# A two-layer graph-attention kernel: x's first third rounded in two parts, one-hots in groups, a wide bias matmul, a split low part and a later bank

## The edit

There are five edits. The first third of x is transposed and rounded as two parts of 256 columns, which lie 1,024 PSUM columns apart; the first projection needs only the first part, the order of the passes over chunks 0 to 2 is changed, one warm-up matmul goes, and ScalarE rounds chunk 4 before it issues two loads. The one-hots of edge columns 20 to 31 are made plain by two VectorE operations instead of twelve, their weights move to the step rows, and the last four step rows read the numbers from PSUM. The bias matmul contracts over 128 rows instead of 33. conv2's low part of tile 1 is made as 512 and 256 columns. In the loop over the heads chunks 0 and 1 are both projected into the first two banks before either goes into the third.

```diff
-            input_hi(0)
+            for k, ready, done in ((0, x_first_ps, x_first_hi_done), (1, xT_ps, xT_hi_done)):
+                act.wait_ge(ready, 1)
+                act.activation(xT_hi[:, k, :], ps[:, x_first_at(k):x_first_at(k) + N], ACT.Copy).then_inc(done, 1)
...
             input_hi(2)
+            split_hi(act, FIRST_PHASE, 4, reused=False)
             load_att(0, b0_as1[0:1, :], b0_ad1[0:1, :], D, reused=False)
-            split_hi(act, FIRST_PHASE, 4, reused=False)
...
-                        at = XT_AT + k * N + i * P
+                        at = (XT_AT + k * N if b > 0 else x_first_at(k)) + i * P
                         last = pe.transpose(ps[:, at:at + P], x_sb[:, i, k * P:(k + 1) * P], ident[:, :])
+                    if k == 0:
+                        last.then_inc(x_first_ps, 1)
                 last.then_inc(xT_ps, 1)
             transpose_x(0)
-            keep_warm(2, PROJ + 2 * BANK)
+            keep_warm(1, ACC)
...
-                if c in (0, 2):
-                    pe.wait_ge(xT_hi_done, c // 2 + 1)
-                    chunk(FIRST_PHASE, c)
-                    for passes in (FIRST_TWO, LAST_ONE):
+                if c in (0, 1, 2):
+                    if c == 0:
+                        pe.wait_ge(x_first_hi_done, 1)
+                    else:
+                        pe.wait_ge(xT_hi_done, c // 2 + 1)
+                    pe.wait_ge(hi_done, c + 1)
+                    for passes in ((0,), LAST_ONE, (1,)) if c == 1 else ((0,), (1,), LAST_ONE):
                         if passes is LAST_ONE:
                             pe.wait_ge(xT_lo_done, c // 2 + 1)
+                        if passes == (1,):
+                            chunk(FIRST_PHASE, c)
...
-        BIAS_ROWS = 33
+        BIAS_ROWS = P
-                pe.matmul(ps[:, to:to + HW], bias_pick[0:BIAS_ROWS, :], bias_rows[part],
+                pe.matmul(ps[:, to:to + HW], bias_pick[:, :], bias_rows[part],
...
             def projection(h):
-                for c in range(CH):
-                    project_chunk(2 * h - 1, h, c, loop=True)
+                for c in (0, 1):
+                    chunk(2 * h - 1, c)
+                    project_tile(c, 0)
+                    project_tile(c, 1, piece=0)
+                pe.wait_ge(z_lo_done, 3 * h - 2)
+                for c in (0, 1):
+                    project_tile(c, 1, piece=1).then_inc(chunk_used, 1)
+                for c in range(2, CH):
+                    project_chunk(2 * h - 1, h, c)
...
+            def plain_hots(first, end):
+                at = (first % per_home) * 2 * N
+                home = hot_homes[first // per_home][:, at:at + (end - first) * 2 * N]
+                shape = [P, end - first, P]
+                dve.tensor_tensor(home.rearrange("p (t n) -> p t n", n=2 * N)[:, :, 0:P],
+                                  iota_ps[:, 1:1 + P].rearrange("p (t n) -> p t n", t=1).to_broadcast(shape),
+                                  row_of[:, first:end].rearrange("p (t n) -> p t n", n=1).to_broadcast(shape),
+                                  ALU.is_equal).then_inc(hot_done, 1)
...
-            def late_steps(first, end):
+            def late_steps(first, end, numbers=iota[:, :]):
                 for t in range(first, end):
-                    dve.tensor_scalar(step(t), iota[:, :], edges_f[:, 0, t:t + 1], -0.5, ALU.is_ge, ALU.add)\
-                       .then_inc(step_dve_done, 1)
+                    dve.tensor_scalar(step(t), numbers, edges_f[:, 0, t:t + 1], weight_of[:, t:t + 1],
+                                      ALU.is_lt if t >= BELOW_FROM else ALU.is_ge, ALU.mult).then_inc(step_dve_done, 1)
...
-            late_steps(ACT_STEPS + STEPS_EARLY, ET)
+            late_steps(ACT_STEPS + STEPS_EARLY, ET - STEPS_LAST)
             split_lo(dve, FIRST_PHASE, 3)
+            late_steps(ET - STEPS_LAST, ET, iota_ps)
             input_lo(2)
...
-            hots(0, ET)
+            hots(0, ACT_STEPS)
+            for first, end in PLAIN:
+                plain_hots(first, end)
...
+            dve.wait_ge(h_hi_part, 1)
+            dve.wait_ge(h_hi_done, before(A_CONV2) + 1)
             conv2_lo(0)
             weights_tile_lo(A_CONV2, 0)
             inverse_sums(A_CONV2)
-            conv2_lo(1)
+            dve.wait_ge(h_hi_part, NT)
+            conv2_lo(1, slice(N, D))
+            dve.wait_ge(h_hi_done, before(A_CONV2) + NT)
+            conv2_lo(1, slice(0, N))
```

More of the change, by code:

```diff
@@ L231, in build_gnn, with x_first_at @@
         STEPS_AT = T_AT + N - 1
+        def x_first_at(k):
+            return XT_AT + 2 * k * BANK
         COUNT_AT = S_AT + N
@@ L235, in build_gnn @@
         STEPS_EARLY = 5
+        STEPS_LAST = 4
+        BELOW_FROM = (ACT_STEPS + ET) // 2
+        PLAIN = ((ACT_STEPS, 24), (24, ET))
         PACK = 4096.0
@@ L256, in build_gnn @@
         xT_hi_done = sem("xT_hi_done")
+        x_first_ps = sem("x_first_ps")
+        x_first_hi_done = sem("x_first_hi_done")
         xT_lo_done = sem("xT_lo_done")
@@ L659, in _ @@
                 pool.memset(stats[:, n, :, 14:15], EPS * width).then_inc(eps_set, 1)
-            pool.memset(bias_pick[0:BIAS_ROWS, :].bitcast(F32), 0.0).then_inc(pick_set, 1)
+            pool.memset(bias_pick[:, :].bitcast(F32), 0.0).then_inc(pick_set, 1)
             pool.wait_ge(pick_set, 1)
@@ L1115, in pieces, with product @@
                 return ((0, BANK, 0), (BANK, D, BANK)) if i == 0 else ((0, N, D), (N, D, 2 * BANK))
-            def product(at, i, lhs_hi, lhs_lo, w_hi, w_lo, start, stop, bank2_wait=None, piece=None, passes=ALL):
+            def product(at, i, lhs_hi, lhs_lo, w_hi, w_lo, start, stop, piece=None, passes=ALL):
                 last = None
@@ L1123, in product @@
                     for lo, hi, to in pieces(i) if piece is None else pieces(i)[piece:piece + 1]:
-                        if to == 2 * BANK and n == 0 and bank2_wait is not None:
-                            pe.wait_ge(*bank2_wait)
                         last = pe.matmul(ps[:, at + to:at + to + hi - lo], a, b[:, lo:hi],
@@ L1142, in keep_warm, with project_tile, project_chunk @@
                     pe.matmul(ps[:, at:at + BANK], zeros[:, 0:P], zeros[:, :], start=True, stop=True)
-            def project_chunk(p, h, c, loop=False, at=PROJ, between=None):
+            def project_tile(c, i, at=PROJ, **more):
+                return product(at, i, node_tile(xT_hi, c, i), node_tile(xT_lo, c, i), slot_hi(c), slot_lo(c),
+                               c == 0, c == CH - 1, **more)
+            def project_chunk(p, h, c, at=PROJ, between=None):
                 chunk(p, c)
[L1147 to L1155, removed]
+                project_tile(c, 0, at)
+                if between is not None:
+                    between()
+                project_tile(c, 1, at).then_inc(chunk_used, 1)
             def accumulate(p, h, c, tiles=range(NT)):
@@ L1309, in count_edges @@
                 for t in range(ET):
-                    pe.wait_ge(hot_done, t + 1)
+                    pe.wait_ge(hot_done, t + 1 if t < ACT_STEPS else ACT_STEPS + sum(first <= t for first, _ in PLAIN))
                     if t < ACT_STEPS:
@@ L1459, in aggregate_conv2 @@
                     if i == 1:
-                        pe.wait_ge(h_lo0_done, before(A_CONV2) + NT)
+                        pe.wait_ge(h_lo0_done, before(A_CONV2) + NT + 1)
                     part(i, 0, pT_hi, h_hi, True, False)
@@ L1650, in input_lo @@
                 dve.wait_ge(xT_hi_done, b + 1)
-                dve.tensor_tensor(xT_lo[:, 2 * b:2 * b + 2, :].rearrange("p k n -> p (k n)"),
-                                  ps[:, XT_AT + b * BANK:XT_AT + (b + 1) * BANK],
-                                  xT_hi[:, 2 * b:2 * b + 2, :].rearrange("p k n -> p (k n)").bitcast(F32),
+                if b == 0:
+                    of = ps[:, XT_AT:XT_AT + 4 * BANK].rearrange("p (k n) -> p k n", k=2)[:, :, 0:N]
+                else:
+                    of = ps[:, XT_AT + b * BANK:XT_AT + (b + 1) * BANK].rearrange("p (k n) -> p k n", k=2)
+                dve.tensor_tensor(xT_lo[:, 2 * b:2 * b + 2, :], of, xT_hi[:, 2 * b:2 * b + 2, :].bitcast(F32),
                                   ALU.subtract).then_inc(xT_lo_done, 1)
@@ L1674, in _ @@
             dve.tensor_tensor(row_of[:, :], edges_f[:, 1, :], upper[:, :], ALU.subtract).then_inc(edges_split, 1)
-            for at, end, scale in ((0, ACT_STEPS, 1.0), (ACT_STEPS, ET, 2.0)):
+            for at, end, scale in ((0, ACT_STEPS, 1.0), (ACT_STEPS, BELOW_FROM, 2.0), (BELOW_FROM, ET, -2.0)):
                 dve.tensor_scalar(weight_of[:, at:end], upper[:, at:end], scale * (PACK + 1.0) / P, -scale,
                                   ALU.mult, ALU.add).then_inc(edges_split, 1)
-            def late_steps(first, end):
+            def late_steps(first, end, numbers=iota[:, :]):
                 for t in range(first, end):
-                    dve.tensor_scalar(step(t), iota[:, :], edges_f[:, 0, t:t + 1], -0.5, ALU.is_ge, ALU.add)\
```

(12 more changed lines are left out.)

## The computation

```
def gat_conv(x, src, dst, W, a_src, a_dst, b, heads, out_ch):      # block 0: 8 heads of 768, then 1 head of 768
    h = (x @ W).reshape(n, heads, out_ch)
    e = leaky_relu(alpha_src[src] + alpha_dst[dst], 0.2)           # alpha_* = sum over channels of h * a_*
    p = exp(e - segment_max(e, dst)[dst]);  alpha = p / segment_sum(p, dst)[dst]
    return segment_sum(h[src] * alpha[:, :, None], dst).reshape(n, heads * out_ch) + b
x = _layernorm(x + conv2(elu(conv1(x))))                           # block 0
h = relu(layer_norm(gat1(x), g1, be1)) + (x @ Wr1 + br1)           # block 1: 4 heads of 256
x = _layernorm(x + layer_norm(gat2(h), g2, be2) + (h @ Wr2 + br2))  # 1 head of 768
```

## Baseline

| | before |
|---|---|
| median of 3 runs (lowest, highest) | 355.96 us (355.89, 356.36) |
| profiled execution: its own time, its span | 355.77 us, 354.2 us |
| busy: TensorE, its weight loads | 346.7 us (98%), 298.0 us (84%) |
| busy: VectorE, ScalarE, GpSimd | 212.7 us (60%), 222.2 us (63%), 252.4 us (71%) |
| HBM read, mean rate | 64.94 MB, 186 GB/s |
| granted TensorE clock, mean | 0.999 of full speed |
| chain that ended last | PE 81%, DVE 4%, POOL 4%, issue 4%, ACT 3%, DMA 3% |

### Profiler output for the unedited kernel

The page is one execution under the profiler, slowest core; times in us unless marked ns, Lnnn a source line. Parts: engine busy times, 40 slices in busy tenths (PEclk is TensorE's granted clock), DMA queues, the critical chain, the costliest instruction groups (busy, mean ns, idle before and its releaser), DMA issues.

```text
span 354.2 us, 6084 instructions
## 1 busy us (share of the span) xinstructions
PE 346.7 (98%) x2055; PEld 298.0 (84%) x2057; DVE 212.7 (60%) x548; ACT 222.2 (63%) x388; POOL 252.4 (71%) x170
## 2 busy tenths in 40 slices
PE   7999999999999999999999999999999999999994
PEld 4888889889888988988898898899777888788883
DVE  4999883264536327344641824455797897944776
ACT  5997696547736754764775486478686775355601
POOL 2489669566693975869488396779958898597911
PEclk9999999999999999999999999999999999999999
DMA  8978957574746547565555657656463656246002
GB/s 240 324 289 245 394 191 231 204 219 146 252 130 224 178 123 237 151 206 175 181 185 164 207 161 263 195 163 178 133 215 128 220 183 177 91 152 203 2 0 89
DMA packets 24833, 65.95 MB, mean 186 GB/s; under 512 B 1984, under 2 KB 3056, under 8 KB 24816
## 3 DMA queue, kind: packets, MB, share of 16 engines
q1 hardware_dynamic: 21152, 55.81, 47.9%
q10 hardware_dynamic: 3664, 9.92, 9.9%
HBM read 64.94 MB, written 0.79 MB: 186 GB/s over the span
## 4 chain that ended last, share of the span: by engine, by line
PE 81%; DVE 4%; POOL 4%; issue 4%; ACT 3%; DMA 3%; DVEq 0%; ACTq 0%; SPq 0%; POOLq 0%
PE ps L1126 57%; PE ps L1498 10%; PE ps L1229 7%; POOL ring_lo L396 3%; PE ps L1562 2%; DMA raw<-in_L_gnn_W 1%; PE ps L1195 1%; DMA x_sb<-in_x 1%; ACT ring_hi L383 1%; PE ps L1180 1%; DVE stats L1947 1%; PE ps L1450 1%; PE ps L1258 1%; DVE ps L2178 1%; POOL x_sb L682 1%
## 5 line engine op out<-in xcount | busy, mean ns | idle before, releaser
L396 POOL TENSOR_TENSOR ring_lo<-raw,ring_hi 128x768 fp32r<-128x768 f32 x92 | 167.2, 1851 | 65.4 <-ACT ring_hi L383 65.3
L383 ACT ACTIVATE ring_hi<-raw 128x768 fp32r<-128x768 f32 x96 | 77.3, 840 | 35.1 <-PE ps L1126 29.4
L1126 PE MATMUL ps<-ring_hi,zT_hi 128*128 128x256 f32 (+1 forms) x256 | 69.8, 345 | 0.0
L1126 PE MATMUL ps<-ring_lo,zT_hi 128*128 128x256 f32 (+1 forms) x256 | 67.7, 338 | 0.0
L1126 PE MATMUL ps<-ring_hi,zT_lo 128*128 128x512 f32 (+1 forms) x256 | 67.2, 337 | 0.0
L412 POOL TENSOR_TENSOR ring_lo<-raw,ring_hi 128x512 fp32r<-128x512 f32 (+1 forms) x40 | 59.4, 1519 | 10.0 <-ACT ring_hi L405 9.9
L1715 DVE CUSTOM_DVE_ANT_0 e<-ps,att 128x768 f32<-128x768 f32 x36 | 32.5, 956 | 47.2 <-PE ps L1126 47.2
L1126 PE MATMUL ps<-ring_hi,xT_hi 128*128 128x512 f32 x192 | 51.3, 343 | 0.4 <-ACT xT_hi L780 0.3
L1126 PE MATMUL ps<-ring_lo,xT_hi 128*128 128x512 f32 x192 | 50.0, 336 | 0.0
L1126 PE MATMUL ps<-ring_hi,xT_lo 128*128 128x512 f32 x192 | 49.8, 337 | 0.0
L1126 PEld LDWEIGHTS ps<-ring_lo,zT_hi 128*128 128x128 f32 x256 | 43.2, 188 | 5.5
(11 more groups left out here) (202 smaller groups left out, 559.9 us busy)
## 6 DMA issues: line engine op xcount, KB each, us to landing
raw<-in_L_gnn_W SPq DMA_DIRECT2D x54, 768.0 KB, 4.5
raw<-in_L_gnn_Wr SPq DMA_DIRECT2D x8, 768.0 KB, 4.4
att<-in_L_gnn_a_src ACTq DMA_DIRECT2D x10, 384.0 KB, 3.8
att<-in_L_gnn_a_dst ACTq DMA_DIRECT2D x10, 384.0 KB, 4.8
raw<-in_L_gnn_W SPq DMA_DIRECT2D x4, 384.0 KB, 4.9
x_sb<-in_x SPq DMA_DIRECT2D x3, 256.0 KB, 4.6
rows_hc<-in_L_gnn_b SPq DMA_DIRECT2D x1, 512.0 KB, 7.7
rows_hc<-in_L_gnn_g SPq DMA_DIRECT2D x1, 512.0 KB, 8.4
```

What stands on the lines that cost most here:

```text
L383: eng.activation(slot_hi(c), raw_chunk(c), ACT.Copy).then_inc(hi_done, 1)
L396: eng.tensor_tensor(slot_lo(c), raw_chunk(c), slot_hi(c).bitcast(F32), ALU.subtract)\
L1126: last = pe.matmul(ps[:, at + to:at + to + hi - lo], a, b[:, lo:hi], start=start and n == 0 and to != D, stop=stop and n == PASSES - 1, sk ...
```

## Expected

TensorE, busy 98% of the span, was taken as the bound, so time comes only from gaps and lost pace. Start 0.45 + loop 0.9 + bias 0.6 + conv2 0.1 = 2.05 us gained, so 353.9 us; range 353.0 to 355.0.

## Measured

The kernel needs nearly the same time, 0.42% less.

| | before | changed |
|---|---|---|
| median (lowest, highest), 13 runs each | 355.96 us (355.60, 356.89) | 354.61 us (353.71, 355.81) |
| profiled execution: its own time, its span | 355.77 us, 354.2 us | 353.71 us, 352.1 us |

The ratio of the times is 0.9958, with a 95% interval of 0.9944 to 0.9972: faster by 0.4%. The medians differ by 1.35 us; the two profiled executions differ by 2.1 us, and the changed kernel's is the shortest of its 13. Its executions are also further apart: 2.1 us from lowest to highest against 1.3 us before. So the pair of traces shows where time can go, and not yet how much of it goes in a usual execution.

The account below looks back on a forecast made before the run.

Parts of the forecast that it names:

- Bias matmul over 128 rows: Behind the 33-row bias matmul the next starts 0.2 us late; three such switches, if row count causes it, give 0.6 us.
- conv2's low part in two: In conv2, the split lets TensorE have the last low part about 0.1 us earlier.
- The loop: Projection in the head loop: moving the third bank's wait behind some 1 us more matmuls saves about 0.9 us.
- The start: x's first third: rounding 256 columns first brings the first projection matmul to 6.0 us, 0.45 us gained.
- The one-hots: VectorE's edge one-hots: some 2 us of VectorE freed, but no TensorE wait stands there, so nothing gained.
- The strongest way to the other side: First stage and six heads: TensorE waits for low parts, 0.4 us per head, giving 357.0 us; slower had chance 0.02.
- The loop's term for head 2: Late starts of two matmuls into the third bank in head 2's projection: 0.45 us lost, to be recovered.

Follow-up runs that it names:

- changed, again: The changed kernel itself, nothing altered, timed once more against the kernel before: 354.31 against 355.68 us, ratio 0.9956.

## Looking back

### Why the prediction was right, and which of its terms were mis-sized

I forecast 353.9 us (353.0 to 355.0) for 355.96 before; the changed kernel took 354.61 us. The direction and the bound hold: TensorE is 98% busy before and after, no matmul was added, and time came only from its gaps. The forecast was 2.05 us of gain, and 1.35 us was measured (1.37 when it was measured again). The main cause of the gain is the pair of edits late in the kernel: with the wide bias matmul and conv2's split alone it took 354.64 against 355.60 us, 0.96 of the 1.35 us. With the start left as it was and all the rest it took 354.38 against 355.60 us, 1.22 us, so the start's edits bring 0.13 us on top of the others. That the total fell into the range is in part luck: the start and the loop brought less than their terms, the bias matmul, conv2 and perhaps the freed VectorE more. Term by term:

- **Bias matmul over 128 rows, forecast 0.6 us: right and the largest part.** The stretch from the transposes behind conv2 to the last matmul is 85.9 us long in all six traces with the wide bias matmul and 86.7 us in all three without it, 0.8 us. Among them is the kernel in which only this edit and conv2's were made. Both matmuls stream 512 columns, yet behind the one of 33 rows the next matmul started 0.43 us on and behind the one of 128 rows 0.27 us; the start of the bias matmul itself came 0.33 us after the one before it and now 0.24. I had counted only the step behind it, so the term was somewhat too small. That a different number of rows costs time on both sides is what the runs show. The Trainium skill, "TensorEngine Tiling (Array Packing)", section "Key Properties", says that a change of tiling mode drains the engine; the pace on both sides of the 33-row matmul agrees with it, though no run here shows the array's mode.
- **conv2's low part in two, forecast 0.1 us: right in kind,** 0.2 us in every trace that has the edit (conv2's sums take 4.73 to 4.77 us, against 4.95 or 4.96 without it).
- **The loop, forecast 0.9 us: mechanism right, size too large.** I had expected that TensorE no longer waits before its first matmul into the third bank of the projection. That wait did go, and so did the late start of the matmul behind it, 0.1 us: over heads 3 to 7 the traces with the edit are 0.38 to 0.50 us shorter than the kernel before, and those without it differ from it by at most 0.06 us. (Heads are counted from 0; TensorE projects heads 2 to 7 in the edited order.) What failed is the 0.45 us that I took from head 2, the first of them. That stall was the largest of four executions with the old order: the first matmul into the third bank came 0.46 us after the one before it there, and 0.12, 0.23 and 0.12 us after it in three kernels that have the old order too. So the edit is worth some 0.3 to 0.7 us against the other three traces with the old order, and 0.28 us in the medians with the edit alone (ratio 0.9989, 0.9980 to 0.9998), 0.17 us when it alone is undone. The interval of the edit alone allows up to 0.7 us; it doesn't allow 0.9.
- **The start, forecast 0.45 us: not held.** With the start's edits alone the kernel took 355.26 against 355.60 us (ratio 0.9993, 0.9984 to 1.0002), and between the profiled pair only 0.08 us of it is left at 28 us. The 0.34 us in the medians of the edits alone lies elsewhere, as the next point says. The step that failed is the one that let ScalarE round x's first 256 columns at 5.55 to 5.95 us: it took the pace of the transposes (0.63 us for four) from one execution. In the changed kernel's trace they took 1.09 us, and the rounding ran from 5.75 to 6.14 us. And where they did run at full pace and the projection began at 5.73 us, TensorE waited 1.14 us for the second third of x and stood at 9.23 us where the kernel before stood at 8.63. That load took 6.1 us in this execution and 4.6 to 5.3 us in the other eight traces, so how much of a lead usually survives is not shown. My condition was that the low parts keep up; no matmul is shown waiting for them in any trace, and the one wait that took the lead away was for a load.
- **The one-hots, forecast nothing: a term left out.** VectorE is done with them earlier (24.07 against 24.65 us for the start of what follows). I had looked only for a TensorE wait at that place, and there is none. But VectorE's lead reaches head 0's attention weights, and TensorE's transposes of these came late in the kernel before: they came 0.50 us behind the two matmuls ahead of them and come 0.36 us behind now. From head 0's scores to head 1's aggregation the kernel before takes 27.43 us and two others with the old start 27.41 and 27.48; the changed kernel, the one with the start's edits alone and the one without the loop's edit take 27.22 to 27.26. A fourth kernel with the old start takes 27.24 too, VectorE being earlier in it, so these 0.2 us are not sure to be the edit's. I did not ask either what else stood next to the one-hots: the count hangs on ScalarE's step rows too, and these on a load. In one execution of the changed kernel (355.42 us) that load landed late, and the count took 4.81 us instead of 3.54, 1.3 us lost. Whether the new start makes this more likely is not settled. The traces show one thing in favour: ScalarE's broadcast load of b2, issued at 13.5 to 15.0 us and just behind a weight load in the traces with the new start (at 13.1 to 13.8 us with the old one; in the kernel before 0.63 us ahead of that weight load), lands at 22.6 to 24.8 us in all five traces with the new start and at 19.6 to 20.3 us in all four with the old one. Moving the step rows ahead of the two chunks took the stall away and made the kernel slower, 356.12 us, by a wait of 1.8 us elsewhere.
- **The strongest way to the other side, 357.0 us,** by low parts that come late in the first stage and by chunks 0 and 1 coming free later: not seen. Six times 0.4 us on top of 353.9 give 356.3 us; the other 0.7 us were the first stage's, which I had not worked out. From the transposes of x's second third to the count both traces of the pair take 15.91 us. In head 3 of the changed kernel's trace TensorE is done with chunks 0 and 1 at 94.1 us, and ScalarE's next rounding starts only behind the ELU, at 94.61 us and without a wait.

The difference between 2.1 us in the pair of traces and 1.35 us in the medians is that the changed kernel was profiled in its shortest execution, 0.90 us below its median, and the kernel before only 0.19 us below its own, although its trace has the longest stall in head 2. The loop's term for head 2 and the start's term of my sum were both read off one execution, in a stretch that differs by over 1 us between executions.

### What to carry to other kernels

Terms that come from the pace between instructions repeat in every trace and may be summed; terms that come from a wait for a load, or from the first microseconds, are samples of one, and their size should be taken as a range that begins at zero. When a start is brought forward, look up when the next load lands before counting the gain. When an engine off the critical path is freed, follow its lead to the next place where the bounding engine takes its work, and don't stop at the edited lines. A matmul of odd shape in a stream of equal ones cost more than its columns here: read the distance to the next start, ahead of it and behind it, and pad the shape where that is free.

### What the runs showed of the hardware that I had not expected

TensorE came to its full pace at a different time in each execution. The warm-up matmuls start at 1.31 or 1.32 us in all nine traces and follow each other at 0.43 us, the pace of 512 columns at 1.2 GHz. The four transposes of x took 0.63 us in the kernel before, in the one with bias and conv2 alone and in the one without the loop's edit (full pace by 4.9 to 5.1 us), and 1.05 to 1.09 us in others, with full pace from about 6.1 us (start alone), 6.5 us (changed), 7 us (loop alone) and 7.2 us (changed, again). Between the earliest and the latest lie over 2 us, and 0.6 us at x's second third: 8.63 us in the kernel before, 9.26 us with the loop alone, whose start has the same code. The granted clock of the windows view doesn't show it, as in the changed kernel, whose columns are the stretch, its length, busy time and count of each engine, granted clock, DMA share and GB/s:

```profile
0.00:5.00 5.00, 3.59 (x8) 1.04 (x8) 0.63 (x2) 2.27 (x3) 2.33 (x17) 1.00 0.68 157
```

It reads 1.00 while the matmuls go at half pace. The Trainium skill, "TensorE: Matmul & The Clock Gate", section "What's actually happening", says that the gate's window is free-running and isn't reset when a kernel starts, so that the change comes at another point in each run; the nine traces agree with that. The section puts the variation at ±500 ns; here the spread is over 2 us.

A row that stands for many instructions can hide a wait. The 16 matmuls of the count took 1.92 us in one execution and 3.06 us in another, and the summary of TensorE's waits lists none of it.
